# Four batches of expert tiles in place of three

### What does this kernel compute?

```python
def step(carry, inp):                      # mLSTM, chunkwise scan
    C, n, m = carry
    kk, vv, g, a = inp
    m_new = jnp.maximum(g + m, a.max(-1))
    kbar = kk * jnp.exp(a - m_new[..., None])[..., None]
    dec = jnp.exp(g + m - m_new)
    C_new = dec[..., None, None] * C + jnp.einsum('bhld,bhle->bhde', kbar, vv)
    ...
def _L0_ffn_ref(x, Wr, br, W1, b1, W2, b2):
    xf = x.reshape(n, d)
    logits = xf @ Wr.T + br
    probs = jax.nn.softmax(logits, axis=-1)
    top2_prob, top2_idx = jax.lax.top_k(probs, 2)
    comb = jnp.zeros((n, e), x.dtype).at[jnp.arange(n)[:, None], top2_idx].add(top2_prob)
    h = jax.nn.gelu(jnp.einsum('nd,edh->enh', xf, W1) + b1[:, None, :], approximate=False)
    o = jnp.einsum('enh,ehd->end', h, W2) + b2[:, None, :]
    return jnp.einsum('ne,end->nd', comb, o).reshape(b, s, d)
h = _L0_tok_ref(x, L0_tok_pe)              # x: 8 sequences of 2048 ids
h = h + _L0_attn_ref(_layernorm(h), ...)   # 8 heads of 32
h = h + _L0_ffn_ref(_layernorm(h), ...)    # 8 experts, 128 -> 256 -> 128
```

### What was edited?

The batches are 5, 5, 4 and 2 chunks, with 48, 48, 40 and 24 tiles. Two batches are still scheduled during the mixer; the third and the fourth are after it. Numbers derived from the cuts move with them: the first combine stands at tile 60 (68 before), and 20 steps are combined beside the tiles (17 before), 12 after them (15 before).

```diff
-    CUTS = (0, 3 * NC // 8, 3 * NC // 4, NC)
+    CUTS = (0, 5, 10, 14, NC)
+    EARLY_BATCHES = 2
...
-                for b in range(NB - 1):
+                for b in range(EARLY_BATCHES):
                     if st.n == 2 * CUTS[b + 1] + 4:
                         pad_regions(b)
...
-            sp.wait_ge(schedule_in, 16 * (NB - 1))
-            sp.wait_ge(pads_out, 16 * NE * (NB - 1))
+            sp.wait_ge(schedule_in, 16 * EARLY_BATCHES)
+            sp.wait_ge(pads_out, 16 * NE * EARLY_BATCHES)
...
             for first in range(AHEAD, PEELED + 2 * AHEAD, AHEAD):
                 load_tiles(first)
-            pad_regions(NB - 1)
+            for b in range(EARLY_BATCHES, NB):
+                pad_regions(b)
             for g in range(2):
                 wait_dma(sp, h1_stored, Step(NC - 1, g))
             load_tiles(PEELED + 2 * AHEAD)
-            turn_schedule(NB - 1)
+            for b in range(EARLY_BATCHES, NB):
+                turn_schedule(b)
...
+                if 3 <= i < 7:
+                    schedule(NB - 2, i - 3)
```

More of the change, by code:

```diff
@@ L846, in _ @@
             wait(pe_, top_steps, 4, LAST.prev.prev, 1)
-            pe_.wait_ge(schedule_in, 16 * (NB - 1))
+            pe_.wait_ge(schedule_in, 16 * EARLY_BATCHES)
             pe_.wait_ge(b1_placed, 1)
@@ L1352, in combine @@
                 combine_second(st)
-            dve.wait_ge(schedule_in, 16 * (NB - 1))
+            dve.wait_ge(schedule_in, 16 * EARLY_BATCHES)
             e = experts(mybir.EngineType.DVE, 0, AHEAD)
```

### Where does the old version spend its time?

One profiled execution on the slowest core, in us unless ns is written; L12 is line 12 of the kernel. 1 busy time (PEld: TensorE's weight loads), 2 busy tenths in 40 slices (PEclk: granted clock), 3 DMA queues, 4 the chain that ended last, 5 costly groups with the idle time before them and its releaser, 6 DMA issues. The chain is left out here.

```text
span 1841.9 us, 34400 instructions
## 1 busy us (share of the span) xinstructions
PE 1483.3 (81%) x10581; PEld 1217.5 (66%) x10581; DVE 1349.3 (73%) x4380; ACT 804.9 (44%) x2047; POOL 933.8 (51%) x882
## 2 busy tenths in 40 slices
PE   3488989999899997989998999888788988888300
PEld 1277767777677786677776777776677877777200
DVE  4268888888888888888888888898656555555512
ACT  1256455554555544555545555445233333333100
POOL 0232365544566455455546555455431067656776
PEclk8689999999999999999999999999889999999755
DMA  2532322333223333223332233343234466665632
GB/s 78 165 102 88 127 96 101 113 119 127 93 103 114 112 133 115 94 101 112 110 138 95 100 112 110 119 134 94 65 109 131 129 182 200 179 185 174 178 105 80
DMA packets 151296, 222.00 MB, mean 121 GB/s; under 512 B 23847, under 2 KB 128333, under 8 KB 147021
## 3 DMA queue, kind: packets, MB, share of 16 engines
q1 hardware_dynamic: 98317, 123.80, 19.7%
q0 software_dynamic: 30912, 76.07, 14.1%
q10 hardware_dynamic: 21888, 19.93, 3.2%
HBM read 159.24 MB, written 60.48 MB: 119 GB/s over the span
## 5 line engine op out<-in xcount | busy, mean ns | idle before, releaser
L1605 POOL TENSOR_SCALAR_AFFINE_SELECT decay<-decay 128x2048 f32<-128x2048 f32 x64 | 127.0, 2004 | 463.6 <-DMA decay<-stab_dram 463.6
L1649 POOL DMA_INDIRECT expert_rows<-slot_out,out_slots x256 | 246.6, 963 | 186.3 <-DMA slot_out<-tile_out 78.5
L1617 POOL DMA_INDIRECT slot_in<-xn,slot_i x256 | 271.8, 1062 | 131.4 <-issue 73.9
L1473 ACT ACTIVATE decay<-decay,cols 128x128 f32<-128x128 f32 x1024 | 308.4, 387 | 18.1 <-POOL decay L1605 18.0
L735 PE MATMUL bank<-v,decay 128*128 128x132 f32 x2048 | 286.9, 288 | 9.9 <-DVE decay L1014 9.9
L735 PEld LDWEIGHTS bank<-v,decay 128*128 128x128 f32 x2048 | 259.6, 198 | 16.2 <-DVE decay L1014 13.9
L1542 ACT ACTIVATE hidden<-bank,w_now 128x256 f32<-128x256 f32 x304 | 128.6, 471 | 254.6 <-PE bank L863 246.4
L863 PE MATMUL bank<-tile_xT,w_now 128*128 128x256 f32 x608 | 165.6, 396 | 31.6 <-DVE tile_xT L1305 30.9
L1014 DVE TENSOR_TENSOR decay<-bank,decay 128x512 f32<-128x512 f32 x256 | 162.1, 683 | 10.6 <-ACT decay L1473 9.1
L870 PE MATMUL bank<-w_all,hidden 128*128 x1216 | 167.1, 281 | 1.4 <-ACT hidden L1542 1.4
L1588 POOL DMA_INDIRECT x_rows<-table_x,ids_T x132 | 126.0, 955 | 72.2 <-issue 39.9
(11 more groups left out here) (177 smaller groups left out, 2708.9 us busy)
## 6 DMA issues: line engine op xcount, KB each, us to landing
decay<-stab_dram SPq DMA_DIRECT2D x32, 2048.0 KB, 7.0
tile_rows<-slot_in SPq DMA_DIRECT2D x152, 128.0 KB
slot_out<-tile_out ACTq DMA_DIRECT2D x152, 128.0 KB
h<-h_sb SPq DMA_DIRECT2D x32, 256.0 KB, 2.5
h_again<-h SPq DMA_DIRECT2D x32, 256.0 KB, 3.9
out<-out_rows SPq DMA_DIRECT2D x32, 256.0 KB, 2.6
slot_in<-xn,slot_i POOLq DMA_INDIRECT x256, 2.2
expert_rows<-slot_out,out_slots POOLq DMA_INDIRECT x256
```

Source lines behind the costliest of these rows:

```text
L1473: last = A.activation(e, e, ACT.Exp, bias=cols[st.g][:, 0, b * NH + h:b * NH + h + 1])
L1617: Q.indirect_dma_start(out=slot_in[:, :], out_offset=bass.IndirectOffsetOnAxis(ap=slot_i[st.g][:, j:j + 1], axis=0), in_=xn[st.g][:, j % G ...
L1649: Q.indirect_dma_start(out=expert_rows[st.n % AHEAD][:, j, :], out_offset=None, in_=slot_out[0:rows, :], in_offset=bass.IndirectOffsetOnAx ...
```

### What were the times without the change?

| | |
|---|---|
| time, median of 3 runs | 1853.24 us |
| profiled execution: its time, its span | 1843.65 us, 1841.9 us |
| PE, DVE, ACT, POOL busy, share of the span | 81%, 73%, 44%, 51% |
| granted TensorE clock, mean | 0.929 |
| gathers of expert rows (L1649), 256 of them | 963 ns each |
| PE busy in 1440 to 1470, 1740 to 1770 | 28.36 us, 0.00 us |

### What did the forecast say?

Behind the mixer, the loop over the tiles and then GpSimd's gathers for the steps left were taken to bound the kernel. Minus 30, plus 21, plus 16 and plus 3 gave plus 10 us: 1862 us, between 1847 and 1875.

### Faster or slower?

Change in run time: +0.58%.

The kernel with four batches takes 1862.81 us (median of 8 runs, 1858.94 to 1863.88), the kernel before 1851.15 us in 8 runs. The ratio is 1.0058 with a 95% interval of 1.0045 to 1.0072: slower by 10.7 us (8.3 to 13.3) by the ratio, 11.7 by the medians.

The account below looks back on a forecast made before the run.

Parts of the forecast that it names:

- The tail, minus 30 us: GpSimd's gathers after the tiles: 8 steps left to gather instead of 11, 3 steps of 10 us less, minus 30 us.
- Eight tiles, plus 21 us: Loop over the tiles, from first combine to tail: 8 more tiles at about 2.6 us each, plus 21 us.
- SyncE's detour, plus 16 us: SyncE's queue before the load of tile 36: pads 9.7 us and second schedule about 6, nothing hiding them, plus 16 us.
- The clock, plus 3 us: TensorE after its longer stall: granted clock lower for a few tiles, plus 3 us.
- The hand-over, nothing: From mixer to tiles: no gain, since SyncE stood at least 14.1 us in each wait and first loads were early already.

### Why the prediction came close, and where its terms were off

The forecast was slower by 10 us, at 1862; the kernel went from 1851.15 to 1862.81 us. The main cause is that SyncE's detour in front of tile 36 became twice as long on a path that was already the critical one. The detour is what SyncE does between the loads of tiles for each batch scheduled after the mixer: it writes eight pads (tiles of zeros) and takes the batch's schedule to DRAM and back. TensorE's stretch from tile 27 to tile 36 grew from 23.5 to 37.0 us. With the four batches kept and the third batch's pads and schedule moved ahead to tiles 8 to 15, that stretch took 23.4 us and the kernel 1851.58 us, no slower than before. With three batches kept and the pads and the round trip doubled, it took 37.5 us, and the kernel 1867.05. Of the shorter tail, which was the gain to be had (31.7 us), the eight added tiles and the earlier combines used up 26.3.

- *The tail, minus 30 us.* The forecast was that three steps of eight gathers would leave the tail, since four steps are always gathered ahead. It held: 64 gathers in 81.8 us where there were 88 in 112.7, and minus 31.7 us from the last tile's W1 to the end. (The forecast called 1834.26 the last landing; it is the start of the last gather, which lands 2.5 us later; the difference hardly changes by it.) The fourth batch's last tiles were no new wait: the first gather of the tail starts 0.26 us after the combine ahead of it, and the 64 follow one another every 1.25 to 1.39 us.
- *Eight tiles, plus 21 us: mis-sized.* From tile 60 to the last W1 the kernel took 26.3 us more. From tile 68 on it passed 92 tiles where there were 84, in 239.8 us where it had taken 217.9: 21.9 for the eight tiles, as forecast. But the combines also start eight tiles earlier, at tile 60, and tiles 60 to 68 took 21.7 us where they had taken 17.2, which is 4.5 more. In a kernel with the same number of tiles and four batches cut so that the combines begin at tile 68, tiles 60 to 68 took 17.5 us. The sum counted the tiles that were added and forgot the tiles that changed stretch.
- *SyncE's detour, plus 16 us: right in kind, a little large.* It was counted as 9.7 us for the pads and about 6 for the schedule. Sixteen pads took 18.0 us, eight had taken 9.2 (from the first load of their rows' numbers, at 1407.73, to 1416.91), plus 8.8; the second schedule took 5.2 us (1444.85 to 1450.07), with a wait of 2.56 us for its store where the forecast took the 3.90 of the kernel before. Of these 14 us 13.5 showed in the stretch. That nothing hid them is shown by the two kernels of the first paragraph, the one with the third batch's part moved ahead and the one with the pads and the round trip doubled.
- *The clock, plus 3 us: too large.* No row of the kernel before gave the 3 us. The clock did fall, to 0.84 and 0.88 in the two stretches around the stall where it had been 1.00. Tile 32, behind the stall of 11.7 us, took 3.9 us where it had taken 2.6, but TensorE then waited for tile 36 in any case. Behind that wait the four tiles from 36 to 40 took 9.6 us where they took 8.7, so about 1 us. On this the Trainium skill ("TensorE: Matmul & The Clock Gate", "What's actually happening") says that matmuls after idleness run at half the clock and that activity gives the full clock back; the trace agrees with 1.71 us against 0.89 for the same eight instructions. With the third batch's part moved ahead the clock fell too, to 0.57 behind a stall of 2.9 us (1439 to 1443), while before the change it stayed at 1.00 around its stall of 2.7 us; what made the difference is open.
- *The hand-over, nothing.* SyncE still stood 29.8 and 23.7 us in its two waits for the last sums ahead of the tiles, so the first loads were early in both kernels. The profiles differ by 9.9 us before tile 0, but mixers of the same code differed by 12 us from run to run, and the kernel with the third batch's part moved ahead has the mixer code of the change and was no slower than the kernel before.

The mechanism was right, but that the sum came so close is in part luck, as errors offset one another: the tiles were 5 us too small in it, the detour and the clock together over 4 too large. From tile 0 to the end the profiled runs differ by 9.5 us, the medians by 11.7; the 2 us between are within the scatter of the mixer and stay open.

### What carries over to other kernels?

Before a batch is split, look for what is done once for each batch and where it stands: eight pads (9.2 us) and a round trip of 0.3 KB or less (5.2 us for the second one here) are small beside 1850 us, but in the queue that also loads the tiles they hold up every load behind them, and if the chain of waits already runs through them, a further batch costs their full length, as it did here (13.5 of 14 us). Put such work ahead of loads that have slack, one piece at a time, as with the third batch's part moved to tiles 8 to 15 (11.2 us less in all, although tiles 0 to 27 took 2.8 us more). And weigh a shorter tail against the rounding of partly filled tiles: three steps of gathers fewer were worth 31.7 us, and eight tiles with the earlier combines took 26.3 of it.

### What did the runs show of the hardware that was not expected?

- The same code takes different times from one profiled run to the next: with unchanged mixer code the transpose of tile 0 started at 1330.5, 1331.1 and 1342.7 us in three profiled runs. Two single profiles cannot settle a difference of 10 us in that stage.
- SyncE's wait for the store of a schedule to DRAM, two DMAs of 0.1 or 0.2 KB, was 3.90 us before and 3.83 and 2.56 us in the change, longer than that for a 128 KB load of tile rows (2.15 us) in the same chain. The 3.90 and the 3.83 (40 numbers in each DMA) came right behind four loads of 128 KB in the same queue; the 2.56 (24 numbers), and the 3.38 us of the second store in the kernel with the detour doubled (40 numbers), did not. How much of the wait is queueing and how much goes with the count is open. The Trainium skill ("DMA: Bandwidth & Descriptors", "Anatomy of one DMA — SWDGE (gpsimd) path") puts the fixed part of a DMA at about 2.0 us, whatever its size, for DMAs that GpSimd issues; SyncE issued these, so they do not test that figure.
